# Order of the gate and up low-rank products of an expert pair's first two blocks

### Which function is being tuned?

```python
def _fused_linear(x, W, qa, qb, scale, w):
    out = x @ W.T
    a = jnp.einsum('th,krh->tkr', x, qa)
    b = jnp.einsum('tkr,khr->tkh', a, qb)
    mix = jnp.einsum('tkh,tk->th', b, w)
    return out + scale[None, :] * mix

def expert(muW, gW, gqa, gqb, gs, uW, uqa, uqb, us, dW, dqa, dqb, ds, w):
    xe = x + w @ muW.T
    gate = jax.nn.silu(_fused_linear(xe, gW, gqa, gqb, gs, w))
    up = _fused_linear(xe, uW, uqa, uqb, us, w)
    return _fused_linear(gate * up, dW, dqa, dqb, ds, w)

outs = vmap(expert)(...)                       # 8 experts
y = jnp.einsum('fth,tf->th', outs, scalar)
```

### Which lines change?

In `low_rank_mm`'s callers the gate's six low-rank products of blocks `q` and `q + 1` move behind the two dense `in_mm` of up, directly ahead of up's six. `srep(q + 1)` moves behind the twelve, and also behind `low_rank_out(p - 1)` (in the first pair `shared_down(1)`), which had followed up's six. The wait on `mask_added` becomes 4 for both. No product is added or dropped, and the programs of the other engines are as before.

```diff
@@ low_rank_mm
-                pe.wait_ge(mask_added, 6 * p + (2 + 2 * up if len(qs) == 2 else 5 + up))
+                pe.wait_ge(mask_added, 6 * p + (4 if len(qs) == 2 else 5 + up))
@@ the loop over pairs
                 srep(q)
                 in_mm(q, 0)
                 in_mm(q + 1, 0)
-                low_rank_mm((q, q + 1), 0)
                 in_mm(q, 1)
                 in_mm(q + 1, 1)
-                srep(q + 1)
-                if p == 0:
-                    shared_down(1)
+                low_rank_mm((q, q + 1), 0)
                 low_rank_mm((q, q + 1), 1)
                 if p:
                     low_rank_out(p - 1)
+                else:
+                    shared_down(1)
+                srep(q + 1)
                 in_mm(q + 2, 0)
```

### Where does the old version spend its time?

One profiled execution on the slowest core, in us unless ns is written; L12 is line 12 of the kernel. 1 busy time (PEld: TensorE's weight loads), 2 busy tenths in 40 slices (PEclk: granted clock), 3 DMA queues, 4 the chain that ended last, 5 costly groups with the idle time before them and its releaser, 6 DMA issues.

```text
span 270.8 us, 3380 instructions; the slowest of 8 cores (264.9 to 270.8 us)
## 1 busy us (share of the span) xinstructions
PE 228.5 (84%) x1194; PEld 162.9 (60%) x1194; DVE 154.2 (57%) x349; ACT 126.3 (47%) x210; POOL 106.6 (39%) x105
## 2 busy tenths in 40 slices
PE   8798105879999879978968999999999999999990
PEld 2554003339988879836344565768577756876780
DVE  1558986999536799996966931651143125213235
ACT  3026649554695961441039767343554154302200
POOL 6110022000074143131766729497295829510412
PEclk9779755799999975997999999999999999999996
DMA  5589200000024520240303304730153020000002
GB/s 122 179 247 317 89 0 0 0 2 1 2 89 114 162 74 0 61 122 31 105 0 106 100 1 104 214 106 29 28 163 108 0 91 3 0 2 0 0 0 77
DMA packets 13746, 19.31 MB, mean 71 GB/s; under 512 B 1697, under 2 KB 12066, under 8 KB 13730
## 3 DMA queue, kind: packets, MB, share of 16 engines
q1 hardware_dynamic: 13442, 18.97, 23.6%
q10 hardware_dynamic: 288, 0.14, 0.2%
HBM read 18.57 MB, written 0.52 MB: 71 GB/s over the span
## 4 chain that ended last, share of the span: by engine, by line
PE 45%; DVE 28%; ACT 11%; POOL 7%; issue 5%; DMA 3%; DVEq 0%; SPq 0%; ACTq 0%
PE bank_yy L396 13%; PE bank_ab L396 8%; PE bank_g L396 8%; PE bank_u L396 6%; PE bank_d L396 6%; PE bank_r L396 4%; ACT late L1280 3%; POOL hid_lo L1593 3%; DMA early<-in_w_in_t 3%; ACT acts L1280 2%; DVE bn L802 2%; DVE late L991 2%; ACT L1284 1%; DVE tmp L1109 1%; DVE late L974 1%
## 5 line engine op out<-in xcount | busy, mean ns | idle before, releaser
L1593 POOL TENSOR_TENSOR hid_lo<-tmp,hid_hi 128x512 fp32r<-128x512 f32 (+1 forms) x15 | 20.7, 1392 | 20.6 <-ACT hid_hi L1280 20.6
L396 PE MATMUL bank_yy<-late 128*128 128x128 f32 (+2 forms) x192 | 25.7, 300 | 3.0 <-issue 1.9
L1101 DVE TENSOR_TENSOR tmp<-tmp,bank_r 128x512 f32<-128x512 f32 (+1 forms) x12 | 8.2, 686 | 34.7 <-ACT tmp L1280 26.0
L396 PEld LDWEIGHTS bank_yy<-late 128*128 128x128 f32 x192 | 25.3, 216 | 3.9 <-issue 3.8
L1593 POOL TENSOR_TENSOR raw<-raw,gu_hi 128x480 f32<-128x480 f32 x16 | 20.5, 1302 | 9.6 <-ACT gu_hi L1280 9.6
L1593 POOL TENSOR_TENSOR var_eps<-mv,powers 128x2 f32<-128x2 f32 (+1 forms) x10 | 2.5, 251 | 50.2 <-DVE mv L806 50.2
L1280 ACT ACTIVATE hid_hi<-tmp 128x512 fp32r<-128x512 f32 (+1 forms) x15 | 9.3, 632 | 20.7 <-DVE tmp L1109 20.6
L1593 POOL TENSOR_TENSOR mask_w<-late,mask_w 16x480 fp32r<-16x480 f32 x8 | 10.9, 1361 | 19.2 <-ACT mask_w L1280 19.0
L396 PE MATMUL bank_u<-late,wg 128*128 128x512 f32 x16 | 9.6, 733 | 8.3 <-ACT late L1280 3.9
L414 PE MATMUL bank_yy<-ident,early 128*128 128x128 f32 x24 | 4.6, 356 | 12.5 <-DVE early L818 12.5
L1593 POOL TENSOR_TENSOR raw<-raw,sgu_hi 128x352 f32<-128x352 f32 x4 | 3.6, 934 | 29.0 <-ACT sgu_hi L1280 29.0
(11 more groups left out here) (356 smaller groups left out, 694.1 us busy)
## 6 DMA issues: line engine op xcount, KB each, us to landing
late<-in_w_gu SPq DMA_DIRECT2D x16, 240.0 KB, 3.0
raw<-in_w_gu SPq DMA_DIRECT2D x16, 240.0 KB, 2.9
early<-in_x SPq DMA_DIRECT2D x3, 512.0 KB, 6.6
raw<-in_w_down SPq DMA_DIRECT2D x4, 256.0 KB, 3.5
raw<-in_w_qb SPq DMA_DIRECT2D x4, 224.0 KB, 2.7
raw<-in_s_qb SPq DMA_DIRECT2D x4, 224.0 KB, 3.5
raw<-in_w_sgu SPq DMA_DIRECT2D x4, 176.0 KB, 6.5
raw<-in_w_dqa SPq DMA_DIRECT2D x4, 160.0 KB, 2.3
```

Of the source, the lines that this page charges most:

```text
L396: return nc.tensor.matmul(out, lhs, rhs, start=start, stop=stop, skip_group_check=True)
L1101: tt(t[0:m, :], t[0:m, :], bank_r[0:m, :], ALU.mult).then_inc(srep_taken, 1)
L1593: return nc.gpsimd.tensor_tensor(out, a, b_, op)
```

### How fast was the old version?

| | before |
|---|---|
| median of the runs | 272.27 us |
| the profiled execution's own time | 272.6 us |
| its span on the slowest core (core 7) | 270.8 us |
| TensorE busy (matmul) | 228.5 us, 84% of the span |
| VectorE busy | 154.2 us, 57% |
| ScalarE busy | 126.3 us, 47% |
| GpSimd busy | 106.6 us, 39% |

### What was expected?

TensorE was taken to run nearly without gaps in the pairs, with GpSimd's weight chain ending beside it. Pair terms 3.2 + 3.2 + 0.8 - 0.4 = 6.8 us slower gave 279.0 us, range 276.0 to 281.5.

### What happened to the run time?

Slower: a run takes 3.9% more time than it did.

The changed kernel takes 283.1 us (median of 11 runs, 282.39 to 287.51), beside 273.75 us for the kernel before on the same chips: 1.039 times as long, 95% interval 1.034 to 1.045, so some 10.7 us slower. The medians, here and in the experiments, count every execution, the slow ones too; each ratio with its interval compares the fast executions alone, here 283.45 us with 272.73 us in the mean. The prediction said slower, by 6.8 us, at 279.0 us; the time lies above its range.

A forecast was written before the change was run, and what follows sets the result against it.

The forecast's parts named there:

- One merged cluster of 64-row products saves an entry and an exit: On TensorE, merging two clusters of 64-row products saves 0.4 us a pair, 1.6 us in all.
- The gate's banks are finished 3.2 us later: Gate's banks finish only behind up's dense products; both silus start about 3.2 us later, and ScalarE's weight conversions follow.
- TensorE would wait 3.8 us: At low_rank_in in the second pair, TensorE comes 0.4 us earlier and waits 3.8 us for qb_lo instead of 0.21.
- So the second pair loses 3.2 us, and the third ... another 3.2.: Late weights for the next pair cost the second pair 3.2 us and the third another 3.2 us.
- The first pair would lose 0.8 us: In the first pair the later scale's product delays scaled, hidden and its low parts, for which pair_down waits: about 0.8 us.
- The chain of weight conversions hangs on the silus: GpSimd's back-to-back conversions, 195.91 to 203.91 us in the second pair, slide as a whole with the silus, to about 207.1.
- The other side: If GpSimd's chain catches up inside its idle time, only saved entries and exits count: 270.7 us; no separate chance given.

### Why was the prediction right in its direction and too small in its size?

The main cause of the loss: the new order makes two inputs of one in-order GpSimd program late, the next pair's weights (behind the silus) and the hidden rows (behind the scale's product), so TensorE waits 3.76 and 4.01 us for the next pair's last weights where it had waited 0.21 and 0.47; and behind each of these waits its clock is at half, which on the slowest core costs another 2.9 and 2.3 us. With ScalarE's conversions of the next weights put ahead of the silus, the second block's scale product put ahead of the output products, and the twelve low-rank products left together, those waits were 0.59 and 0.94 us, the clock stayed at 1.00 and the kernel took 273.18 us, 1.005 times before.

Point by point:

- One merged cluster of 64-row products saves an entry and an exit, sized at 0.4 us a pair. Right: before the change, products at four places around such a cluster are 0.31 to 0.34 us apart instead of 0.23; from its first product the second pair reached the wait in 15.15 us instead of 15.54, 0.39 us earlier, and the last pair, which has no weights to wait for, ran 0.37 us shorter.
- The gate's banks are finished 3.2 us later, the silus slide by that, and the weight conversions that stand behind them in ScalarE's program slide too. Right: from the pair's start the silu came 3.24 us later, and the last weights 3.16 us later.
- TensorE would wait 3.8 us. Right: 3.76 and 4.01 us.
- "So the second pair loses 3.2 us, and the third ... another 3.2." This is the step that failed. It priced the wait as idle time alone and left all work behind it at its old speed. The second pair lost 6.0 us (25.71 to 31.74): 3.55 of added wait, less 0.39 saved, and 2.87 because the products behind the wait ran at a granted clock of 0.50. The third lost 5.4 us, 2.27 of them in that way. The missing term is 5.1 us on this core. It was tested: with sixteen idle products in each of the two waits the weights came no earlier, but the granted clock stayed at 1.00 and the two pairs were 2.84 and 2.19 us shorter. The term differs between cores: against the same cores of the changed kernel the idle products shortened the two pairs by 5.0 to 5.1 us on four cores, and by 2.8 to 3.1 on the four where half clock lasted about 3 us. The time of that kernel, 1.029 times before (1.019 to 1.039), points the same way but overlaps the interval of the change (1.034 to 1.045). The trace of the kernel before has the price of such a return: the same four products at a granted clock of 1.00, and at 0.50 in a stretch where TensorE had mostly idled. It also has a wait of 3.21 us, at 56.08 us, behind which the clock read 1.00 (rows: start us, us, instruction, idle before).

```profile
24.18 1.96 PE L396 MATMUL bank_u<-late,wg 128*128 128x512 f32 x4 [1.16 <-issue]
45.75 3.78 PE L396 MATMUL bank_u<-late,wg 128*128 128x512 f32 x4 [3.38 <-ACT late L1280]
56.08 1.96 PE L396 MATMUL bank_u<-late,wg 128*128 128x512 f32 x4 [3.21 <-ACT acts L1280]
```

- The first pair would lose 0.8 us, a size given with no row for it. Undersized: it lost 1.5 (27.04 to 28.51). TensorE waited 0.93 us for VectorE before it could write the bank of the scale's product again, and 0.97 us instead of 0.32 for the hidden rows' low parts. With the scale's product directly behind the twelve low-rank products, this pair was back at 27.13 us.
- The chain of weight conversions hangs on the silus. Right for the changed kernel, but half of the cause: with the conversions taken ahead of the silus alone, the chain stopped at the hidden rows and waits of 2.06 and 2.33 us stayed (1.022 times before); with the gate's six products put back ahead of up's dense products alone, waits of 2.07 and 2.33 us stayed (1.028 times before). Nor are the hidden rows the whole: with the scale's product put ahead of the output products alone, waits of 3.03 and 3.27 us stayed (1.036 times before). The prediction had charged the late scale's product to the first pair only; in the two pairs behind it, it was hidden under the later silus.
- The other side, that only the saving counts and the kernel ends 1.6 us faster, did not come about, and with nearly all of the waits taken away it did not either: the scale's product ahead of the output products waits 0.70 us a pair for VectorE, more than the 0.4 saved.

Sum on the slowest cores: 1.5 + 6.0 + 5.4 - 0.4 = 12.5 us in the four pairs, of which the span shows 10.3, since the core shown after the change had started its pairs 2.3 us earlier (158.91 us against 161.17; before the change that start lies between 155.25 and 161.17 on the eight cores).

The Trainium skill, "TensorE: Matmul & The Clock Gate", section "HAM oscillation — how this bites in real kernels", describes a kernel whose TensorE waits for data between groups of products, loses its full clock in the wait and starts every next group at half rate. The trace agrees: 0.50 behind the waits of 3.76 and 4.01 us on all eight cores, and 1.00 where idle products filled them.

### What carries over to other kernels?

When a change makes the fullest engine wait for several microseconds, price the work behind the wait as well as the wait, and look for stretches in the trace of the same kernel where that engine comes back from idling. Price it as a range: cores of one execution with the same wait lost between 1.3 and 2.9 us behind it. When a producer is moved back in one engine's order, list what stands behind its consumers in the other engines' programs: here a silu that is a few microseconds late holds up weights that have nothing to do with it. And where an in-order program joins two late inputs, making one of them early shows only the gap to the other; take both away before calling either the cause.

### What did the runs show of the hardware that was not expected?

Waits of the same length did not all end alike. With the conversions ahead of the silus, a wait of 2.06 us was followed by a fall of the granted clock on seven cores (on one of them 0.62 in the mean from 206.0 to 210.5 us) and by none on the eighth; the longer wait of 2.33 us in the next pair was followed by none on any. With the gate's six products put back ahead of up's dense products, the 2.06 us were followed by a fall on all eight cores and the 2.33 us on three. Where it fell, the pair took 1.6 us more (28.8 us beside 27.2, 29.4 beside 27.8). The products behind such a wait could start at 1.00 and lose the clock only about 1 us later. What decides this was not tried.

Behind the waits of 3.8 to 4.1 us in the changed kernel the clock was at 0.50, or fell to it within the first microsecond, on every core, but for about 3 us on four of them and for 5 to 6 us on the other four.

Filling the wait with idle products brought back 2.8 to 5.1 us in the two pairs, by core, without the weights coming any earlier: the granted clock stayed at 1.00.
